# Rope's squares added on GpSimd, half the norm matmuls, and a reordered opening in an attention and expert kernel

## What was changed

The rope squares go to a small buffer of two slots (`A_RSQ`), and GpSimd adds them in place to the head's own squares, in steps that have no mask, two steps or more after they were made. A norm product is then four matmuls, not eight, and both follow one of the value projections. In the opening TensorE runs matmuls on ones before and between the first transposes, whose copies are shared out anew; the fourth x tile of the second group is loaded behind two more weight blocks and turned inside the second group, whose first three products are split into columns 0 to 384 and 384 to 512. In the second group the order of VectorE's statistics changes.

```diff
@@ -28,7 +28,6 @@
 O_ID = 0
 O_KEEP = 128
 O_ONES = 256
-O_OH = 384
 O_ATTRB = 448
 O_WAB = 480
 O_RSTQ = 640
@@ -62,6 +61,7 @@
 A_P = 70400
 A_AT = 73472
 A_OW = 75008
+A_RSQ = 103680
 NP = 6
 NAT = 3
 
@@ -100,18 +100,18 @@
 
 (S_MEAN, S_VAR, S_VARR, S_T0, S_RSTD, S_MEAN1, S_VAR1, S_VARR1, S_T01, S_RSTD1, S_NEGM1, S_ZR,
  S_S2G, S_DEN, S_REC, S_GA, S_F0, S_F1, S_F2) = range(19)
-X_BEHIND = (5, 6, 7, 9)
-TR_AT = ((6, 7, 9, 10), (4, 6, 8, 10), (), ())
-LN_AT = ((4, 6, 8, 9), (0, 2, 4, 6), (0, 2, 4, 6), ())
-
-SEMS = ("const", "ident", "set_rdy", "eps", "ha_mb", "ha_rdy", "small", "awb_pe", "aw_act", "x_in0", "x_in1", "x_in2", "x_in3",
+X_BEHIND = (5, 6, 7, 11)
+TR_AT = ((6, 7, 9, 11), (4, 6, 8, 10), (), ())
+LN_AT = ((4, 6, 8, 11), (2, 5, 7, 8), (0, 2, 4, 6), ())
+
+SEMS = ("const", "ident", "ones", "set_rdy", "eps", "ha_mb", "ha_rdy", "small", "awb_pe", "aw_act", "x_in0", "x_in1", "x_in2", "x_in3",
         "xs_in0", "xs_in1", "xs_in2", "xs_in3",
         "w_in0", "w_in1", "w_in2", "w_in3", "w_in4", "w_in5", "w_in6", "w_in7", "w_in8", "w_in9",
         "w_in10", "w_in11", "w_in12", "w_in13", "ln_var", "ln_log", "ln_rstd", "h_rdy", "t_pe",
         "t_ev", "a_pe", "a_ev", "ks_rdy", "ks_pe", "rk_log", "rk_rdy", "kvl_ev", "kr_st0", "kr_st1",
         "kr_st2", "kr_st3", "q_ev", "acc", "qs_pe", "rq_log", "rq_rdy", "wow", "wu", "wv", "wrt",
         "wq0", "wq1", "wr0", "wr1", "wkv0", "wkv1", "kr_in0", "kr_in1",
-        "pj_pe", "pj_ev", "sq_rdy", "bp_rdy", "bl_act", "bs_act",
+        "pj_pe", "pj_ev", "sq_rdy", "sa_rdy", "bp_rdy", "bl_act", "bs_act",
         "bias_rdy", "s_pe", "exp_act", "mask_rdy", "pv_pe", "at_ev", "at_st0",
         "at_st1", "at_st2", "o_pe", "x2_ev", "at_pre", "at_in0",
         "at_in1", "at_in2", "at_in3", "xr_in0", "xr_in1", "xr_in2", "xr_in3",
@@ -161,17 +161,17 @@
     kn = [("kn", h, t) for t in range(4)]
     qn = [("qn", h, t) for t in range(4)]
     v = [("v", h, t) for t in range(4)]
-    nk, nq = [("nk", h, 0)], [("nq", h, 0)]
+    norms = [("nk", h, 0), ("nq", h, 0)]
     if h == 0:
-        order = kn + qr + nk + qn + v[:2] + nq + v[2:]
+        order = kn + qr + qn + v[:2] + norms + v[2:]
     elif h == NH - 1:
-        order = qn + kn[:2] + nq + kn[2:] + v[:1] + nk + v[1:]
+        order = qn + kn + v[:1] + norms + v[1:]
     elif qr:
-        order = qr[:1] + kn + qr[1:] + nk + qn + v[:1] + nq + v[1:]
+        order = qr[:1] + kn + qr[1:] + qn + v[:1] + norms + v[1:]
     else:
-        order = kn + qn[:1] + nk + qn[1:] + v[:1] + nq + v[1:]
-    size = {"kn": (4, 216), "qn": (12, 216), "qr": (12, 216), "v": (16, 57), "nk": (8, 110),
-            "nq": (8, 110)}
+        order = kn + qn + v[:1] + norms + v[1:]
+    size = {"kn": (4, 216), "qn": (12, 216), "qr": (12, 216), "v": (16, 57), "nk": (4, 150),
+            "nq": (4, 150)}
     return [(kind, at, t, *size[kind]) for kind, at, t in order]
 
 
@@ -186,10 +186,10 @@
     return G_BASE[h] + max(n for n, g in enumerate(GROUPS[h]) if g[0] == kind)
 
 
-def sq_done(h, kind):
-
-    first = "nq" if h == NH - 1 else "nk"
-    return 14 * h + (14 if kind != first else 8 if first == "nq" else 6)
+def sq_count(h, kind, part):
+
+    own = [g[:3] for g in GROUPS[h] if g[0] in ("kn", "qn")]
+    return 8 * h + own.index((kind, h, part))
 
 
 def fill_table(h):
@@ -214,6 +214,8 @@
             goal = max(goal, own[0] + FIRST_FILL)
         while todo and (spent + done < goal or n == LAST_FILL):
             num, kind, whose, part, size, ns = todo[0]
+            if kind == "nk" and table[n] or todo[0][1] == "v" and table[n] and table[n][-1][1] == "nq":
+                break
             take = size - at if n == LAST_FILL or kind in ("nk", "nq") else min(
                 size - at, max(1, int((goal - spent - done) / ns)))
             table[n].append((num, kind, whose, part, at, at + take, size))
@@ -226,6 +228,23 @@
 
 
 FILL = [fill_table(h) for h in range(NH)]
+
+
+def adds_table(h):
+
+    table = [[] for _ in range(NS)]
+    todo = []
+    for n, (qg, j, _) in enumerate(STEPS):
+        free = j < 4 * qg
+        while free and todo and todo[0][0] + 2 <= n and not table[n]:
+            table[n].append(todo.pop(0)[1])
+        todo += [(n, (kind, whose, part)) for _, kind, whose, part, _, end, size in FILL[h][n]
+                 if end == size and kind in ("kn", "qn")]
+    assert not todo
+    return table
+
+
+ADDS = [adds_table(h) for h in range(NH)]
 O_FIRST, O_LAST = 2, NS
 LAST_PIECES = (((0, 2), (2, 4)), ((0, 2), (2, 3), (3, 4)))
 
@@ -515,6 +534,9 @@
             e.memset(strided_cols(AB, A_V + 128, 16, 132, 1), 1.0)
             e.memset(strided_cols(AB, A_V + 2112 + 128, 16, 132, 1), 1.0)
             e.memset(B(A_KR[1], 2048, 0, 64), 0.0).then_inc(S["set_rdy"], 1)
+            for _, (kind, whose, part, _, _) in enumerate(GROUPS[0]):
+                if kind in ("kn", "qn"):
+                    pool_add_squares(e, whose, kind, part)
             e.wait_ge(S["qs_pe"], 4)
             for k in range(14):
                 pool_load_ow(e, k)
@@ -532,6 +554,8 @@
                         dg = B(A_P + 512 * (st % NP) + 128 * r, 128)
                         e.tensor_tensor(dg, dg, B(O_KEEP, 128), ALU.mult).then_inc(
                             S["mask_rdy"], 1)
+                    for kind, whose, part in ADDS[h][n]:
+                        pool_add_squares(e, whose, kind, part)
                     if h == NH - 2 and n == 24:
                         e.wait_ge(S["pj_pe"], G_BASE[NH - 1] + 4)
                         e.wait_ge(S["at_pre"], 16)
@@ -545,6 +569,20 @@
                             e.dma_start(B(P_VA + 2048 * q, 2048),
                                         va[:, 2048 * q:2048 * q + 2048]).then_inc(S["wv"], 16)
 
+        def pool_add_squares(e, h, kind, part):
+
+            u = sq_count(h, kind, part)
+            r0, r1 = 64 * (h % 2), 64 * (h % 2) + 64
+            e.wait_ge(S["sq_rdy"], 2 * u + 2)
+            own = B(sq_at(kind, part), 512, r0, r1)
+            e.drain()
+            e.tensor_tensor(own, own, B(A_RSQ + 512 * (u % 2), 512, r0, r1), ALU.add).then_inc(
+                S["sa_rdy"], 1)
+            e.drain()
+
+        def sq_at(kind, part):
+            return A_SQ + 512 * part + (2048 if kind in ("qn", "nq") else 0)
+
         def pool_load_wab(e, w):
             s = w_slot(w)
             e.dma_start(B(O_W + 2048 * s, 2048), wab[w]).then_inc(S[f"w_in{s}"], 16)
@@ -562,19 +600,30 @@
 
 
         def tensor_program(e):
+            e.wait_ge(S["ones"], 1)
+            pe_warm(e, 150, 7)
             e.wait_ge(S["ident"], 16)
             for c in range(4):
                 pe_tr(e, c)
+                pe_warm(e, (60, 24, 12, 12)[c], 7 if c < 3 else 0)
             for g in range(4):
                 for b in range(12):
-                    pe_first(e, 12 * g + b, g, b)
+                    if g == 1 and b == 0:
+                        for d in range(3):
+                            pe_first_part(e, 12 + d, 1, d, 0, 384)
+                            if d == 1:
+                                pe_tr(e, 7)
+                        for d in range(3):
+                            pe_first_part(e, 12 + d, 1, d, 384, 512)
+                    if g != 1 or b > 2:
+                        pe_first(e, 12 * g + b, g, b)
                     if b == 5:
                         e.wait_ge(S["ks_rdy"], g + 1)
                         if g >= 1:
                             e.wait_ge(S["rk_log"], g)
                         e.matmul(PB(5), B(O_ONES, 128), B(P1_ACCB, 512), start=True, stop=True,
                                  skip_group_check=True).then_inc(S["ks_pe"], 1)
-                    if b in TR_AT[g]:
+                    if b in TR_AT[g] and b < 11:
                         pe_tr(e, 4 * g + 4 + TR_AT[g].index(b))
             e.wait_ge(S["small"], 32)
             e.matmul(PB(7, 0, NE), B(O_WAB, 128, 0, NE), B(O_ATTRB, NE, 0, NE),
@@ -612,6 +661,12 @@
                 pe_out_step(e, i)
             pe_out_end(e)
 
+        def pe_warm(e, count, bank):
+
+            for _ in range(count):
+                e.matmul(PB(bank, 0, 128), B(O_ONES, 128), B(O_ONES, 128), start=True, stop=True,
+                         skip_group_check=True)
+
         def pe_tr(e, c):
 
             wait_h(e, c)
@@ -639,6 +694,22 @@
                 m = e.matmul(PB(n % NBA), B(s + 128 * k, 128), B(HT(g, k), 512),
                              start=(k == 0), stop=(k == 15), skip_group_check=True)
             m.then_inc(S["a_pe"], 1)
+
+        def pe_first_part(e, n, g, w, t0, t1):
+
+            if t0 == 0:
+                e.wait_ge(S["a_ev"], n - NBA + 1)
+            if w == 0 and t0 == 0:
+                e.wait_ge(S["t_ev"], 8 * g + 6)
+            if w == 0 and t0 > 0:
+                e.wait_ge(S["t_ev"], 8 * g + 8)
+            s = O_W + 2048 * w_slot(w)
+            for k in range(16):
+                m = e.matmul(PB(n % NBA, t0, t1 - t0), B(s + 128 * k, 128),
```

(87 more changed lines are left out.)

## The computation

```python
h = layernorm(x)
q = rmsnorm(h @ q_a_w) @ q_b_w              # 1536 -> 16 heads x (128 + 64 rope)
kv_raw = h @ kv_a_w                         # 512 latent + 16 heads x 64 rope
kv = rmsnorm(kv_raw[..., :512]) @ kv_b_w    # 16 heads x (128 key + 128 value)
k = concat(kv[..., :128], kv_raw rope part)
probs = softmax(causal(q @ k.T / sqrt(192)))
x = x + (probs @ v) @ o_w
h2 = layernorm(x)
sc = h2 @ Wr.T                              # 32 experts, top 2, softmax, renormalized to g
out = sum over s of g[s] * (h2 @ U[s]) @ V[s]
x = x + out * (0.9 + 0.2 * (g @ sigmoid(attr @ Wa[0])))
```

## Where the time went without the edit

| What | Value |
|---|---|
| median of 3 runs | 1477.41 us (1476.61 to 1477.57) |
| profiled execution, its time | 1478.17 us |
| profiled execution, its span | 1476.6 us |
| PE (TensorE) busy | 1439.4 us, 97% of the span |
| DVE (VectorE) busy | 700.6 us |
| ACT (ScalarE) busy | 518.4 us |
| POOL (GpSimd) busy | 168.7 us, of it 114.2 us in 256 mask products of 128x128, 451 ns each |

### Profiler output for the unedited kernel

The page is one execution under the profiler, slowest core; times in us unless marked ns, Lnnn a source line. Parts: engine busy times, 40 slices in busy tenths (PEclk is TensorE's granted clock), DMA queues, the critical chain, the costliest instruction groups (busy, mean ns, idle before and its releaser), DMA issues.

```text
span 1476.6 us, 28342 instructions; the slowest of 8 cores (1471.7 to 1476.6 us)
## 1 busy us (share of the span) xinstructions
PE 1439.4 (97%) x9697; PEld 762.7 (52%) x9697; DVE 700.6 (47%) x1442; ACT 518.4 (35%) x916; POOL 168.7 (11%) x358
## 2 busy tenths in 40 slices
PE   4999999999999999999999999999999999999998
PEld 2444444444355655556656565565655444444443
DVE  4655313433454444454444544445442555556555
ACT  3423221111145555555555555555566000000001
POOL 3000000000211111211112111221122000000000
PEclk9999999999999999999999999999999999999999
DMA  9965551000773202232022220322269776667523
GB/s 209 225 178 150 112 106 30 1 0 1 129 133 51 37 16 44 37 51 37 12 48 37 48 37 12 51 37 37 37 136 173 139 178 147 153 147 175 139 79 100
DMA packets 141095, 128.13 MB, mean 87 GB/s; under 512 B 117920, under 2 KB 122144, under 8 KB 135072
## 3 DMA queue, kind: packets, MB, share of 16 engines
q1 hardware_dynamic: 127472, 83.19, 22.9%
q0 software_dynamic: 13488, 43.14, 18.3%
HBM read 115.70 MB, written 29.36 MB: 98 GB/s over the span
## 4 chain that ended last, share of the span: by engine, by line
PE 89%; DMA 5%; DVE 2%; issue 1%; DVEq 1%; SPq 1%; ACT 1%; POOL 0%; ACTq 0%; POOLq 0%
PE PS L639 18%; PE PS L830 17%; PE PS L767 13%; PE PS L876 9%; PE PS L852 8%; PE PS L854 8%; PE PS L824 4%; PE PS L706 4%; PE PS L819 4%; PE PS L797 3%; DMA AB<-wab 3%; DMA AB<-x 1%; PE PS L835 1%; PE PS L753 1%; DVE AF L891 1%
## 5 line engine op out<-in xcount | busy, mean ns | idle before, releaser
L1327 ACT ACTIVATE AB<-PS,AF 128x512 bf16<-128x512 f32 (+3 forms) x640 | 396.7, 623 | 328.1 <-PE PS L854 311.3
L639 PE MATMUL PS<-AB 128*128 128x512 bf16 x1536 | 336.3, 381 | 1.6 <-DVE AB L956 0.9
L830 PE MATMUL PS<-AB 128*128 128x512 bf16 x1152 | 312.9, 381 | 0.0
L639 PEld LDWEIGHTS PS<-AB 128*128 128x128 bf16 x1536 | 150.3, 98 | 182.6 <-issue 5.3
L876 PEld LDWEIGHTS PS<-AB 128*128 128x128 bf16 x2176 | 167.0, 98 | 127.3 <-issue 18.1
L876 PE MATMUL PS<-AB 128*128 128x129 bf16 x2176 | 228.2, 220 | 0.0
L852 PE MATMUL PS<-AB 128*128 128x512 bf16 (+3 forms) x640 | 222.0, 347 | 0.7 <-ACT AB L1327 0.5
L854 PE MATMUL PS<-AB 128*128 128x512 bf16 (+3 forms) x640 | 222.1, 347 | 0.0
L767 PE MATMUL PS<-AB 128*128 128x512 bf16 x960 | 216.0, 379 | 0.0
L1150 DVE TENSOR_TENSOR AB<-PS,AB 128x512 bf16<-128x512 f32 x96 | 66.4, 692 | 256.6 <-PE PS L830 256.6
L533 POOL TENSOR_TENSOR AB<-AB 128x128 bf16<-128x128 bf16 x256 | 114.2, 451 | 579.0 <-ACT AB L1327 578.4
(11 more groups left out here) (107 smaller groups left out, 1047.1 us busy)
## 6 DMA issues: line engine op xcount, KB each, us to landing
AB<-x SPq DMA_DIRECT2D x28, 1024.0 KB, 8.4
out<-AB SPq DMA_DIRECT2D x14, 1024.0 KB, 6.1
AB<-wab POOLq DMA_DIRECT2D x24, 512.0 KB, 12.8
AB<-ow POOLq DMA_DIRECT2D x16, 512.0 KB, 22.8
attn_spill<-AB SPq DMA_DIRECT2D x64, 128.0 KB, 2.1
AB<-qbn POOLq DMA_DIRECT2D x16, 384.0 KB, 9.0
AB<-x POOLq DMA_DIRECT2D x4, 1024.0 KB, 29.8
AB<-kvb POOLq DMA_DIRECT2D x16, 256.0 KB, 7.5
```

The costliest lines, as they stand in the source:

```text
L639: m = e.matmul(PB(n % NBA), B(s + 128 * k, 128), B(HT(g, k), 512), start=(k == 0), stop=(k == 15), skip_group_check=True)
L830: m = e.matmul(PB(bank), B(w + 128 * k, 128), QLAT(part, k), start=(k == 0), stop=(k == size - 1), skip_group_check=True)
L1327: e.activation(B(A_P + 512 * (st % NP) + o, w), PB(st % 2, o, w), ACT.Exp, bias=F(F_NB + h % 2, 1), scale=SCALE).then_inc(S["exp_act"], 1)
```

## A guess before measuring

TensorE was taken to bound the kernel from 400 to 1050 us, so matmul time removed there should come off the end. Savings less 0.7 and 1 us of costs gave -13, taken as -14: 1463.5 us, range 1457 to 1470.

## Timing with the edit

New time over old: 1.0522, so slower.

The changed kernel takes 1554.58 us (median of 5) against 1477.57 us: ratio 1.0522, 95% interval 1.0509 to 1.0535, so it is 77 us slower. The forecast was 1463.5 us.

A forecast was written before the change was run, and what follows sets the result against it.

The forecast's parts named there:

- the sum: Whole kernel: -7 - 1 - 2.5 - 0.6 - 0.6 - 3 + 0.7 + 1 = -13 us, taken as -14.
- The way to slower: GpSimd's late additions hold norm products or masks, so TensorE waits 1.5 us per head: +10 us, 1487 us; slower: chance 0.04.
- One price for every head: Slower case: late GpSimd additions hold TensorE by the same 1.5 us in every head, 24 us in all.
- Halved norm products: Two norm products in each of 16 heads: one matmul pass of about 0.22 us goes from each, 7 us saved.
- shrinking gaps: Around a norm product: gaps may shrink as well, so the sum of -13 us was taken as -14.
- Additions cost TensorE nothing beyond head 0: All heads: the sum counts a wait for GpSimd's last addition, about 1 us, only at head 0's first product.
- Head 0: Ahead of head 0's first product: 1.9 us wait goes, about 1 us wait for GpSimd's last addition comes, net 1 us.
- The opening: Opening and second group: savings of 2.5, 0.6, 0.6 and 3 us, against 0.7 us of split-product work and 1 us of weight waits.
- 0.6 us earlier: Opening: shorter transposes and better spread copies let the first products start about 0.6 us earlier.
- the wait for a weight that was to go: Opening: the 0.6 us wait for a weight goes, with x's last tile moved behind it.
- the split products: Second group: 48 more matmuls and weight loads in the split products cost 0.7 us.

## Looking back

### Why the prediction was wrong

The change was forecast to save 14 us and cost 77 us. The step that failed is the price of the additions on GpSimd: the sum has 1 us for them in head 0 and nothing anywhere else, and no term for the drains that come with them. The main cause of the 77 us is the pair of drains that the change puts on GpSimd around each addition of squares. A drain there waits until the transfers that GpSimd has issued have landed, not only its arithmetic: behind 14 weight loads of 512 KB and two smaller ones, the drain ahead of the first addition in the steps stood for 38.1 us, until 455.6 us, and the last transfer landed at 455.0. The masks of the diagonal blocks stand behind it in GpSimd's order, and TensorE waited 37.1 us for one of them; behind head 14, with five transfers in flight, it waited 21.7 us for the additions. With the drains replaced by semaphore waits and nothing else changed the kernel took 1486.4 us instead of 1554.6, so 67 of the 77 us are theirs. With drains alone put into the kernel before, one in each head and one more behind the loads of head 14, and no additions, it took 1504.8 us (one execution) instead of 1476.7, and it stood still in these same two places.

Point by point:

- *The way to slower: late additions that hold TensorE by 1.5 us in every head, 1487 us, with a chance of 0.04.* This named the right engine at the wrong price. It counted the width of an addition and looked at no drain, though the diff shows both drains and the page shows GpSimd as the issuer of the weight loads. For the kernel without drains the number is nearly right by chance (1486.4 us): there the heads in the middle lost 0.3 us each and not 1.5, and the new opening was in it. An addition is 1.16 us, 2.6 times a mask product of 451 ns.
- *One price for every head.* The loss is not spread like that. In the changed kernel two heads in the middle cost 2.5 us more than before (95.5 against 93.0 us), 15.9 us in twelve heads, of which 4.1 are left without the drains; 58.8 us of waiting stood in two places that a steady head never shows. No stretch was asked for what GpSimd has in flight.
- *The clock.* The sum has no term for it. In the 39 us of the first stall the granted clock was 0.61 on average, and it stayed at the level of 1.2 GHz until about 4 us after TensorE had begun again. So a long wait cost more than its length, here by about 2 us (an estimate: half of those 4 us).
- *Halved norm products, -7 us.* The pass itself was read rightly: a product went from 0.54 to 0.33 us when four of its matmuls were left out. The Trainium skill (TensorEngine Tiling (Array Packing), Key Properties) says that different tiles can work in parallel; the trace agrees, as four 32-column matmuls of 0.39 us stand in 0.40 us. What failed is that TensorE's time comes off the end one for one. With only these matmuls left out, the kernel took 1473.8 us, 2.9 us less, and by the interval of the ratio between 0.1 and 3.8 us. At every second norm product the next projection waits for VectorE to empty its bank: it starts 0.50 us after the matmul ahead of it where it had been 0.29, and from projection to projection it stays 1.43 us. That TensorE waited less than 1 us in 650 us did not mean that matmul time alone set the pace: at this place the next projection already came 0.07 us later than the usual 0.22 us. The further 1 us that the forecast took for shrinking gaps had no row behind it, and this gap grew.
- *Additions cost TensorE nothing beyond head 0.* False also without drains. The last addition of a head lies between its last squares and its norm products, 1.15 us that were not there before; in the trace without drains TensorE waited 11.3 us ahead of 16 products. Of them 5.8 us were one wait behind head 14, where GpSimd first waited for a projection and issued five loads while the squares lay ready: there its order, and not the length of an addition, is the cause. VectorE waits too, as its two slots are freed by GpSimd. With the additions on VectorE the kernel took 1478.7 us, 7.8 us less than with them on GpSimd, and still no gain, since the evictions of the key projections came late (9.5 us in 17 waits) and the twelve heads in the middle took 563.9 us, against 557.3 before.
- *Head 0: its wait of 1.9 us exchanged for about 1 us.* The wait for the additions is there and measured 1.0 us, but a new wait of 1.5 us for an eviction stands ahead of a query projection, where the norm product used to lie between, so nothing was gained. And head 0's additions stand ahead of the fourteen weight loads, which were issued 20 us later than before (401.8 instead of 381.8 us); a mask behind them cost TensorE another 2.9 us.
- *The opening, -5 us.* Right in most of its steps on a single core: the 96 products took 20.88 us instead of 23.39, the transpose waits fell from 2.7 to 0.6 us, and head 0's query product began 5.5 us earlier. Three terms of the sum missed: the products did not begin 0.6 us earlier but later, at 28.28 us against 27.52 on the slowest core; the wait for a weight that was to go stayed at 0.5 us; and the split products took 10.48 us (5.20 and 5.28, from start to start) where 48 whole ones take 10.44, not 0.7 us more. Why the first products ran slow before is not shown: the first eleven took 0.41 us each, but the granted clock of that stretch reads 1.00 in both kernels. And for the kernel's time it is worth little: with the opening alone the median core was 4.0 us faster and the kernel 1478.1 against 1476.7 us, no measurable difference, because in more than half of the executions one core or two came several us late (six of ten lay above 1478 us). That a core's gain is the kernel's gain was assumed.

What stays open: why single cores run late with the new opening alone, in different executions different ones. The same opening does not always bring it: a core 6 us or more above the median core of its execution came up in six of ten executions with the opening alone, in one of ten with this opening and the additions on VectorE, and in one of nine with the old opening and half the norm matmuls. The latest core took 13 us more than any other of its execution, at a mean granted clock of 0.994 where the others had about 0.998. A mean of 0.994 is 1.2% of 1486 us at the lower level, 18 us, of which half is lost, 9 us; at 0.998 it is 3 us. So the clock would explain about 6 of the 13 us by this estimate, which takes TensorE as busy all that time.

### What to carry to other kernels

A drain on an engine that also issues transfers is to be priced by what that engine has in flight at that place, at the largest burst of loads and not in an average step; where an engine only has to wait for its own arithmetic, a semaphore of that arithmetic cost 0.2 to 0.3 us. Work put on an engine that also issues transfers waits behind them in its order, and they behind it, with or without a drain. Before taking time out of the bounding engine, look at how closely the evictions follow it: here 7 us of matmuls were worth about 3 us. On eight cores judge an opening by the slowest core of several executions, not by one trace.

### What the runs showed of the hardware

GpSimd's drain waited for its own transfers: four stalls (38.1 and 16.3 us in the changed kernel, 23.8 and 16.4 us with drains alone) ended 0.3 to 3 us after the last of them had landed, while masks issued without a drain right behind the same transfers ran at once. In the kernel before, with one drain per head, the heads with only two or three loads in flight lost nothing (93.0 us for two heads, as without): in the one that was read, what was in flight had landed before GpSimd's next work was due. A 64x512 addition on GpSimd took 1.15 us, on VectorE 0.42.
